# Fifth attention: the negated maxima go into the packed queries by DMA, and the attended sums are turned after the maxima

### What is the reference?

```python
def _L1_xattn_ref(query, key, value, mask, Wq, bq, Wk, bk, Wv, bv, Wo, bo):
    B, T, D, H = (2, 256, 128, 16)
    DK = D // H
    q = _split_heads(query @ Wq.T + bq)
    k = _split_heads(key @ Wk.T + bk)
    v = _split_heads(value @ Wv.T + bv)
    scores = jnp.einsum('bhtd,bhsd->bhts', q, k) * scale
    scores = jnp.where(mask[:, None, None, :], scores, -jnp.inf)
    attn = jax.nn.softmax(scores, axis=-1)
    out = jnp.einsum('bhts,bhsd->bhtd', attn, v)
    return out.transpose(0, 2, 1, 3).reshape(query.shape[0], -1, D) @ Wo.T + bo

x = _layernorm(x + _L1_xattn_ref(x, ctx_1024, ctx_1024, mask_BxS2_bk0, ...), axis=-1)
```

### Which lines change?

The negated maxima of steps 1 to 7 no longer pass through TensorE and VectorE. VectorE writes the negated maxima of a sub-slot as two columns of `mx4` (one value for each of 128 queries), and for each column SyncE issues a DMA that puts the 128 values into one row of the packed queries `Yq`: 56 DMAs of 128 x 4 bytes. The scores by key read `Yq` itself, and wait for the eight DMAs of their step. Step 0 still goes through the turn. `Qx` is gone. The scores by query run 8 instead of 7 sub-slots ahead from c = 3 on. The raw sums have a tile for each of the four t; the copy of the sums stands two exponentials later; the first two `v4_turn` come at c = 30 and 31, the third right after the loop, in two banks by turns; all four `norm_heads` stand after the last maximum. The clearing of `mxt` moves within stage 3's GpSimd work, and SyncE issues stage 5's first loads ahead of the new DMAs.

```diff
--- before.py
+++ after.py
@@ -727,7 +727,8 @@
         Qrh = sb("q4_w_hi", [128, 4 * D], F32R, stack=late4)
         Qrl = sb("q4_w_lo", [128, 4 * D], F32R, stack=late4)
         xq = [sg[:, 0, :], sg[:, 1, :], h1[:, 0, :], h1[:, 1, :]]
-        mxt = sb("max4", [128, 2, 2, 128], stack=late4)
+        mxt = sb("max4", [128, 2, 128], stack=late4)
+        mx4 = sb("max4_negated", [128, 2 * 4 * 4, 2], F32R, stack=late4)
 
 
 
@@ -1163,9 +1164,8 @@
                 if u == 4:
                     q4_weights_hi(pool)
                 if u == 6:
+                    pstep(pool, pool.memset(mxt[:], 0.0))
                     q4_weights_lo(pool)
-                if u == 8:
-                    pool.memset(mxt[:], 0.0).then_inc(s_mz, 1)
             norm_pool(pool, 3)
 
         def head_project(pe, j):
@@ -1373,15 +1373,14 @@
         KBANK = (4, 5, 7)
 
         s_qw = sem("q4_w_split")
-        s_mz = sem("max4_cleared")
         s_qp = sem("q4_projected")
         s_qe = sem("q4_copied")
-        s_qy = sem("q4_split_made")
+        s_qy = sem("q4_split_made_then_first_max_in")
         s_qyp = sem("q4_split_made_pool")
         s_xs = sem("scores4_by_query")
         s_xm = sem("max4_taken")
         s_xt = sem("max4_T")
-        s_xq = sem("max4_in_operand")
+        s_xw = [sem(f"max4_of_step_landed_{i}") for i in range(2)]
         s_ST = sem("scores4_by_key")
         s_xe = sem("exp4_done")
         s_xp = sem("attended4_summed")
@@ -1390,7 +1389,7 @@
         s_xo = sem("attended4_normed")
         s_x4t = sem("attended4_turned")
         s_x4c = sem("attended4_turned_copied")
-        O4 = tiles(psum[:, 2, :]).rearrange("p t (h w) -> p t h w", h=4)
+        O4 = [tiles(psum[:, 2 * i, :]).rearrange("p t (h w) -> p t h w", h=4) for i in range(2)]
 
         def q4_weights_hi(pool):
             pstep(pool, pool.tensor_copy(Qrh[:], at["Qr_w"]))
@@ -1425,10 +1424,6 @@
                 pe.wait_ge(s_qyp, t)
             if m >= 2:
                 pe.wait_ge(s_xm, m - 1)
-            if m % 4 == 2 and m >= 6:
-                pe.wait_ge(s_xq, (m - 2) // 4)
-            if m % 8 == 3 and m >= 19:
-                pe.wait_ge(s_xo, (m - 11) // 8)
             q = slice(b * S + i * 128, b * S + i * 128 + 128)
             for a in range(2):
                 r = slice((2 * pair + a) * HROWS, (2 * pair + a) * HROWS + HROWS)
@@ -1441,7 +1436,7 @@
             s, pair = n // 8, n // 4 % 2
             t, b = s // 2, s % 2
             if n % 8 == 0:
-                pe.wait_ge(s_xq, s + 1)
+                pe.wait_ge(s_xw[s % 2], (s + 1) // 2 * 8 * 16)
             for a in range(2):
                 for j in (n % 4, n % 4 + 1):
                     if a == 0:
@@ -1449,7 +1444,7 @@
                             pe.wait_ge(s_xe, n - n % 4 + j - 2)
                     r = slice(j * HROWS, j * HROWS + HROWS)
                     k = b * SC + (2 * pair + a) * 128
-                    ins = pe.matmul(psum[:, KBANK[(n - n % 4 + j) % 3], a * S:a * S + S], KX[r, t, k:k + 128], Qx[r, t, b * S:b * S + S],
+                    ins = pe.matmul(psum[:, KBANK[(n - n % 4 + j) % 3], a * S:a * S + S], KX[r, t, k:k + 128], Yq[r, t, b * S:b * S + S],
                                     start=True, stop=True)
                     if a == 1:
                         ins.then_inc(s_ST, 1)
@@ -1465,25 +1460,22 @@
                 r = slice((2 * (1 - m % 2) + a) * HROWS, (2 * (1 - m % 2) + a) * HROWS + HROWS)
                 pe.matmul(psum[:, 1 + 2 * a, :], Yq[r, 3, 0:128], KX[r, 3, 0:512], start=True, stop=True)
 
-        def q4_turn(pe, s):
-
-            pe.wait_ge(s_xm, min(4 * s + 5, 4 * STEPS) if s else 4)
+        def q4_turn(pe):
+
+            pe.wait_ge(s_xm, 4)
             for i in range(2):
-                ins = pe.transpose(psum[:, 0 if s else 7, i * 128:i * 128 + 128], mxt[:, s % 2, i, :], ident)
+                ins = pe.transpose(psum[:, 7, i * 128:i * 128 + 128], mxt[:, i, :], ident)
             ins.then_inc(s_xt, 1)
 
         def k4_scores(pe, n):
 
             s, pair, j = n // 8, n // 4 % 2, n % 4
             t, b = s // 2, s % 2
-            if n % 8 == 0:
-                pe.wait_ge(s_xq, s + 1)
-            if n >= 2:
-                pe.wait_ge(s_xe, n - 1)
+            pe.wait_ge(s_qy, 2)
             r = slice(j * HROWS, j * HROWS + HROWS)
             for a in range(2):
                 k = b * SC + (2 * pair + a) * 128
-                ins = pe.matmul(psum[:, KBANK[n % 3], a * S:a * S + S], KX[r, t, k:k + 128], Qx[r, t, b * S:b * S + S],
+                ins = pe.matmul(psum[:, KBANK[n % 3], a * S:a * S + S], KX[r, t, k:k + 128], Yq[r, t, b * S:b * S + S],
                                 start=True, stop=True)
             ins.then_inc(s_ST, 1)
 
@@ -1510,11 +1502,11 @@
         def v4_turn(pe, t):
 
             pe.wait_ge(s_xc, t + 1)
-            pe.wait_ge(s_xm, min(8 * t + 18, 4 * STEPS))
-            if t:
-                pe.wait_ge(s_xo, t)
-            for i in range(TT):
-                ins = pe.transpose(psum[:, 2, i * 128:i * 128 + 128], OS[:, i * 128:i * 128 + 128], ident)
+            pe.wait_ge(s_xm, 4 * STEPS)
+            if t >= 2:
+                pe.wait_ge(s_xo, t - 1)
+            for i in range(TT):
+                ins = pe.transpose(psum[:, t % 2 * 2, i * 128:i * 128 + 128], OS[:, t, i * 128:i * 128 + 128], ident)
             ins.then_inc(s_xr, 1)
 
         def stage4_tensor(pe):
@@ -1534,7 +1526,7 @@
             hold_clock(pe, 4, 3)
             q4_scores(pe, 4)
             hold_clock(pe, 4, 3)
-            q4_turn(pe, 0)
+            q4_turn(pe)
             pe.wait_ge(s_qe, 4)
             hold_clock(pe, 6, 3)
             k4_scores(pe, 0)
@@ -1547,16 +1539,16 @@
                 if c == 26:
                     hold_clock(pe, 1, 2)
                 if 2 * c + 2 < 8 * STEPS:
-                    both_scores(pe, 2 * c + 2, c + 7)
-                if c % 4 == 2 and c // 4 + 1 < STEPS:
-                    q4_turn(pe, c // 4 + 1)
+                    both_scores(pe, 2 * c + 2, c + 7 if c < 3 else c + 8)
                 if c < 2:
                     hold_clock(pe, 6, 2)
                 else:
                     v4_attend(pe, c // 2 - 1, c % 2)
-                if c >= 11 and c % 8 == 3:
-                    v4_turn(pe, c // 8 - 1)
-            hold_clock(pe, 1, 3)
+                if c == 2:
+                    q4_scores(pe, 10)
+                if c >= 4 * STEPS - 2:
+                    v4_turn(pe, c - 4 * STEPS + 2)
+            v4_turn(pe, 2)
             for a in range(2):
                 v4_attend(pe, 2 * STEPS - 1, a)
             hold_clock(pe, 1, 3)
@@ -1588,7 +1580,7 @@
 
             def o_copy(t):
                 act.wait_ge(s_xp, 4 * t + 4)
-                act.activation(OS[:], psum[:, 6, :], ACT.Copy).then_inc(s_xc, 1)
+                act.activation(OS[:, t, :], psum[:, 6, :], ACT.Copy).then_inc(s_xc, 1)
 
             for t in range(4):
                 q_copy(t)
@@ -1597,7 +1589,7 @@
                 if n >= PS4:
                     act.wait_ge(s_xp, (n - PS4) // 4 + 1)
                 act.activation(P4[:, n % PS4, :], psum[:, KBANK[n % 3], :], ACT.Exp, scale=SCALE4).then_inc(s_xe, 1)
-                if n % 16 == 3 and n > 16:
+                if n % 16 == 5 and n > 16:
                     o_copy(n // 16 - 1)
             o_copy(3)
             act.wait_ge(s_x4t, 1)
@@ -1605,7 +1597,7 @@
             norm_scalar(act, 4)
 
         def stage4_vector(dve):
-            dve.wait_ge(s_mz, 1)
+            dve.wait_ge(s_qw, 1)
 
             def q_split():
 
@@ -1617,51 +1609,45 @@
 
                 s, i, pair = m // 4, m // 2 % 2, 1 - m % 2
                 dve.wait_ge(s_xs, m + 1)
-                if s >= 2 and m % 4 == 0:
-                    dve.wait_ge(s_xt, s - 1)
-                rows = mxt[:, s % 2, i, :].rearrange("p (h r) -> p h r", h=4)
-                dve.tensor_reduce(rows[:, 2 * pair:2 * pair + 2, ROW_MAX], psum[:, 2 * (m % 2):2 * (m % 2) + 2, :], AX,
-                                  ALU.max).then_inc(s_xm, 1)
-
-            def put_max(s):
-                dve.wait_ge(s_xt, s + 1)
-                if s == 0:
-                    dve.wait_ge(s_qy, 1)
-                t, q = s // 2, slice(s % 2 * S, s % 2 * S + S)
-                dve.scalar_tensor_tensor(Qx[:, t, q], psum[:, 0 if s else 7, 0:S], at["sel"][:, SEL_MAX:SEL_MAX + 1],
-                                         Yq[:, t, q].bitcast(F32), ALU.mult, ALU.add).then_inc(s_xq, 1)
+                scores = psum[:, 2 * (m % 2):2 * (m % 2) + 2, :]
+                if s:
+                    dve.tensor_reduce(mx4[:, m, :], scores, AX, ALU.max, negate=True).then_inc(s_xm, 1)
+                else:
+                    rows = mxt[:, i, :].rearrange("p (h r) -> p h r", h=4)
+                    dve.tensor_reduce(rows[:, 2 * pair:2 * pair + 2, ROW_MAX], scores, AX, ALU.max).then_inc(s_xm, 1)
+
+            def put_first_max():
+                dve.wait_ge(s_xt, 1)
+                dve.wait_ge(s_qy, 1)
```

(42 more changed lines are left out.)

### What does the profiler show before the change?

How to read it: one execution, slowest core, us unless ns; L and a number is a source line. 1 busy time by engine, 2 the same in 40 slices (tenths; PEclk the granted TensorE clock), 3 DMA queues, 4 the chain that set the end, 5 groups by cost and what they waited for, 6 DMA issues and landing times.

```text
span 366.0 us, 6339 instructions
## 1 busy us (share of the span) xinstructions
PE 337.5 (92%) x2085; PEld 244.1 (67%) x2085; DVE 222.0 (61%) x474; ACT 194.6 (53%) x436; POOL 131.4 (36%) x155
## 2 busy tenths in 40 slices
PE   5698998999799998899999999999889999999994
PEld 4445856577577776676677777654344467998893
DVE  1747746868589988445876675588778226112125
ACT  2156646667567786343655550547675725535330
POOL 0113435059744457710557443450000006352501
PEclk9999999999899999999999999999999999999999
DMA  5800200036656676000000000300000001123210
GB/s 180 359 3 3 67 26 3 0 114 208 183 161 212 219 224 209 0 0 2 1 2 2 1 2 0 118 0 2 2 0 3 2 0 30 59 58 102 71 30 29
DMA packets 14648, 24.56 MB, mean 67 GB/s; under 512 B 2008, under 2 KB 7520, under 8 KB 14496
## 3 DMA queue, kind: packets, MB, share of 16 engines
q1 hardware_dynamic: 14624, 24.25, 20.4%
HBM read 23.85 MB, written 0.39 MB: 66 GB/s over the span
## 4 chain that ended last, share of the span: by engine, by line
PE 70%; DVE 13%; POOL 6%; issue 5%; ACT 4%; DMA 2%; POOLq 0%; SPq 0%; ACTq 0%; DVEq 0%
PE psum L258 8%; PE psum L260 8%; PE psum L259 8%; PE psum L1757 5%; PE psum L1504 4%; DVE max L1623 4%; PE psum L1257 3%; PE psum L1452 3%; PE psum L1213 3%; PE psum L1244 3%; PE psum L192 2%; PE psum L1231 1%; POOL pair_lo L847 1%; PE psum L1208 1%; PE psum L253 1%
## 5 line engine op out<-in xcount | busy, mean ns | idle before, releaser
L847 POOL TENSOR_TENSOR pair_lo<-pair_raw,pair_hi 128x384 fp32r<-128x384 f32 x33 | 33.3, 1014 | 50.6 <-ACT pair_hi L881 26.8
L258 PE MATMUL psum<-xh,pair_hi 128*128 128x512 f32 x98 | 40.8, 416 | 2.6 <-POOL pair_lo L847 2.3
L1599 ACT ACTIVATE exp<-psum 128x512 f32<-128x512 f32 x64 | 34.7, 595 | 15.3 <-PE psum L1452 10.5
L259 PE MATMUL psum<-xh,pair_lo 128*128 128x512 f32 x98 | 39.2, 400 | 0.0
L260 PE MATMUL psum<-xl,pair_hi 128*128 128x512 f32 x98 | 39.2, 400 | 0.0
L1623 DVE TENSOR_REDUCE max<-psum 128x2 f32<-128x1024 f32 x32 | 37.4, 1218 | 2.1 <-PE psum L1435 2.0
L216 POOL TENSOR_TENSOR rstd<-vare,minus_half 128x4 f32<-128x4 f32 x5 | 5.1, 1018 | 77.4 <-DVE vare L203 67.6
L1801 ACT ACTIVATE expert_hidden<-psum,expert_up_bias 128x512 f32<-128x512 f32 x32 | 21.2, 691 | 18.9 <-PE psum L260 18.7
L1825 DVE SCALAR_TENSOR_TENSOR experts_summed<-psum,comb,experts_summed 128x128 f32<-128x128 f32 x28 | 7.9, 344 | 37.8 <-PE psum L1757 37.8
L1150 POOL TENSOR_TENSOR probs<-probs,prob_sums_inverse 128x512 f32<-128x512 f32 x16 | 16.6, 1040 | 38.1 <-DVE prob_sums_inverse L1334 38.1
L192 PE MATMUL psum<-k_packed,identr 128*128 128x512 f32 x101 | 28.6, 410 | 0.0
(11 more groups left out here) (319 smaller groups left out, 799.2 us busy)
## 6 DMA issues: line engine op xcount, KB each, us to landing
weights_spread<-combine_weights_t SPq DMA_DIRECT2D x56, 128.0 KB, 3.0
pair_raw<-pairs_w SPq DMA_DIRECT2D x28, 192.0 KB, 2.9
expert_up_raw<-up_w SPq DMA_DIRECT2D x8, 258.0 KB, 2.7
expert_down_raw<-down_w SPq DMA_DIRECT2D x8, 256.0 KB, 2.6
head_w_raw<-heads_w SPq DMA_DIRECT2D x8, 192.0 KB, 4.6
pair_raw<-pairs_w SPq DMA_DIRECT2D x5, 256.0 KB, 9.1
pk_cross<-pack_cross SPq DMA_DIRECT2D x1, 1026.5 KB, 9.5
pk_masked<-pack_masked SPq DMA_DIRECT2D x1, 646.5 KB, 10.7
```

What stands on the lines that cost most here:

```text
L258: pe.matmul(out_, wh, ah, start=start, stop=False, skip_group_check=skip)
L259: pe.matmul(out_, wl, ah, start=False, stop=False, skip_group_check=skip)
L847: pool.tensor_tensor(wlo[:, slot, :], raw[:, slot, 0:384], whi[:, slot, 0:384].bitcast(F32), ALU.subtract).then_inc(s_wlo, 1)
L1599: act.activation(P4[:, n % PS4, :], psum[:, KBANK[n % 3], :], ACT.Exp, scale=SCALE4).then_inc(s_xe, 1)
```

### How long did it take before?

| what | value |
|---|---|
| time, median of 3 runs | 367.66 us (366.92 to 369.17) |
| profiled execution: its time, its span | 367.88 us, 366.0 us |
| mean granted clock of TensorE | 0.989 |
| PE busy, share of the span | 337.5 us, 92% |
| DVE busy, share | 222.0 us, 61% |
| ACT busy, share | 194.6 us, 53% |
| chain that ended last, by engine | PE 70%, DVE 13%, POOL 6%, issue 5%, ACT 4%, DMA 2% |
| `max` on DVE (L1623), 32 reductions of 128x1024 | 37.4 us, mean 1218 ns |
| `exp` on ACT (L1599), 64 of 128x512 | 34.7 us, mean 595 ns |

### Did it help?

The edit cost 5.6% of the run time.

The changed kernel takes 388.21 us (384.40 to 388.84, 4 runs) against 368.42 us before: a ratio of 1.0555, with a 95% interval of 1.0505 to 1.0605. It is slower by 5.6%, outside the forecast range and on the other side.

A forecast was written before the change was run, and what follows sets the result against it. TensorE, VectorE and ScalarE all stand near 5 us a step, 5.4 allowed for coupling; six steps save 7.0 us, less 1.0 and about 0.5, so 5.5 us. Predicted 362.2 us, range 358.5 to 368.5.

The forecast's parts named there:

- the price of a pair on TensorE: Fifth attention's loop without turns: one sub-slot pair per 1.29 us on TensorE, 5.15 us a step.
- The six steps: Fifth attention, scores of step 1 to step 7: 5.4 us a step instead of 6.56, saving 7.0 us.
- start of step 1: Fifth attention: step 1 starts about 1 us later, since its last maximum now needs the DMA pair; costs 1.0 us.
- exposed landings: First DMA landings of the maxima in the fifth attention, not hidden: about 0.5 us lost.
- The way to slower that was named: New DMA path: four-byte pieces land far later, pair 5 us, step 6.9 us, near 372 us; slower in all 0.17.
- 2.8 to 3.5 us estimated for a pair: New DMA path after a maximum: estimate for a pair of DMAs, from issue and landing times, 2.8 to 3.5 us.
- The issue: New DMA path: a small issue takes 0.48 us on the queue.
- The additions, turns and norms: Fifth attention's loop: seven additions, seven pairs of turns, two norms of heads and the waits around them leave it.
- The forecast of 5.5 us less: Whole kernel: 7.0 us saved over six steps, less 1.0 for step 1's start and about 0.5 for first landings.
- the end: End of the fifth attention: three turns replace a hold and turns made within the loop, changing nothing.
- scores 8 ahead just hide the DMAs: Fifth attention: loop of half-slot scores, maximum and DMA pair takes 4.6 to 5.3 us, just hidden by scores 8 ahead.

### Why was the prediction wrong?

**The main cause.** With the scores by query 8 sub-slots ahead in place of 7, their parity against the scores by key flips, and both kinds of scores lie in the same rows of the array. They no longer overlap on TensorE. Without the overlap the loop did not come back from half clock once it had fallen. The clock fell 0.3 us behind the first wait for the new DMAs (1.14 us) and stayed at 0.50 for 65 us, with 2.15 us for each pair of sub-slots (one turn of TensorE's loop) in place of 1.29 us. That the rows decide it is shown on both sides: exchanging the pairs of heads in the scores by query, nothing else, brings the changed kernel from 388.2 to 364.9 us, and the same exchange in the kernel before takes that from 367.2 to 390.2 us, with all its turns and without any DMA of maxima.

On the overlap, the traces at half clock show the scores by query starting 0.01 us behind the first half of the scores by key, and the second half 0.37 us later, where the rows differ; where they are the same, the three start 0.38 and 0.42 us apart. The Trainium skill, "TensorE: Matmul & The Clock Gate", section "The mechanism" in the part on packing small matmuls, puts it so that loading weights overlaps with matmuls in flight only where the row group differs; the trace goes the same way, as the loads of those two kinds of scores start 0.01 us apart in different rows (the changed kernel with the heads exchanged) and 0.17 us apart in the same rows (the changed kernel).

**The step that failed: the price of a pair on TensorE.** The prediction took 1.29 us a pair from a stretch of the loop before and carried it over, as if moving the scores by one sub-slot changed only when they are made. That price held only for scores in different rows and at full clock. In the changed loop a pair takes 1.42 us on average at full clock (measured with holding matmuls in the first wait, where the whole kernel took 365.2 us and TensorE was busy for 32.89 of 33.99 us), and 2.15 us at half clock. The six steps, forecast at 5.4 us each, 32.4 us in all, took 52.85 us. The diff showed the cause: a pair of heads chosen by m % 2, and m moved by an odd number.

**What was left out: the clock.** The prediction saw that the first landings would be late (start of step 1 forecast about 1 us later; measured 0.8 us) and booked about 0.5 us for exposed landings. It did not ask what the idle time would do to the clock, although the trace before has a fall to half clock after a wait of 0.90 us near 273 us, and a return 3.4 us later:

```profile
272.67 0.43 PE L1452 MATMUL psum<-q_packed_with_max,k_packed 32*128 32x256 f32 x1 [0.90 <-ACT exp L1599]
...
272.90:276.30 3.40, 3.40 (x29) 1.30 (x25) 2.19 (x3) 1.83 (x5) 0.00 (x0) 0.50 0.00 0
```

With the overlap in place such falls ended by themselves and were cheap. A wait of 1.14 us at the same point in the kernel before made it 370.6 us, some 3 us slower. With 2.2 us of idle time there it took 375.5 us (one execution), with two falls that ended after 9 and 13 us. Without the overlap the fall lasted for the rest of the loop.

**The way to slower that was named was not the one that came.** The prediction's rival was that pieces of four bytes land far later, 5 us a pair and 372 us. The DMAs landed in 2.0 us by the median, and from the end of a maximum to its landing the chain showed 2.3 and 3.6 us, one below and one just above the 2.8 to 3.5 us estimated for a pair. The issue was mis-sized a little: 0.60 us by the median, where 0.48 us had been taken. The rows it was priced from, called small, are of transfers of 128 KB, and the 2.3 us at the low end of their landings belongs to another DMA; those 56 took 2.7 to 3.7 us.

**What was right, and how much it is worth.** The additions, turns and norms did leave the loop, and at full clock 24 pairs take 33.99 us, against 39.4 us before, 5.4 us less. The forecast of 5.5 us less for the whole kernel would still have been too much: the changed kernel with its clock held takes 365.2 us and with the heads exchanged 364.9 us, 2 to 4 us below the kernel before. With the clock held, 1.9 us of the 5.4 went into the later start of step 1 (250.80 against 248.87), and 1.2 us into the end, which the prediction had put at nothing: from the scores of step 7 to the holding matmuls ahead of the last turn it took 8.55 us in place of 7.4. With both at once the kernel takes 366.7 us, no faster: the DMAs set the pace at 5.7 us a step, where 5.4 us had been allowed (pairs take 1.22 us where nothing waits, but TensorE is busy for only 14.54 of 17.00 us), and in the profiled execution the clock fell once more behind one of their waits. The estimate that scores 8 ahead just hide the DMAs was therefore slightly short: waits of 1.09, 0.85 and 1.56 us remain at the head of steps.

**The rival that fell.** That the loop can't come back because its turns are gone is refuted twice: six turns put back every fourth pair left the clock at 0.50 (394.9 us, one execution), and the kernel before with all its turns stays at half clock too when its scores share rows (390.2 us), for 28 us of that with TensorE busy without a gap. What stays open is why the overlap decides it: in the records TensorE is busy all the time at half clock, in the loop that comes back (10.00 of 10.00 us) as in the one that does not (52.85 of 52.85 us).

### What carries over to other kernels?

When a change shifts how far one stream of small matmuls runs ahead of another, check which rows of the array each pair of neighbours uses; an odd shift can turn overlapping matmuls into serial ones with no instruction added. Busy time alone doesn't show it; the starts in the timeline do. And a new wait of about a microsecond on TensorE should be priced with the granted clock behind it: look in the trace whether this loop has come back from half clock by itself before, and whether the change takes away what let it do so.

### What did the runs show of the hardware that was not expected?

- One loop of short matmuls kept either clock: 0.50 for 65 us after one wait, or 1.00 to its end once 16 long matmuls in a row (5.5 us) had stood in it.
- The same idle time of 1.14 us at the same place dropped the clock in one execution of the same kernel and not in another (the kernel before with that wait: 365.8 us at a mean clock of 0.998, and, on another chip, 368.2 to 373.5 us at 0.963 to 0.985). Nor does the fall always come at once: it came 0.3 us after TensorE went on in the changed kernel, and 2.3 us after it went on in the kernel before with its heads exchanged. Ahead of a wait it can't be said that it is harmless.
- 56 DMAs of 128 x 4 bytes from 128 partitions into one row added 8,064 packets (22,712 against 14,648), and cost the issuing engine 0.60 us each, 4.8 us for the eight of a step. That is 144 packets for each DMA of 128 elements.
